# Scatters with addition into a table of sums, every shared batch ahead of the experts, one copy to the output

### What does this kernel compute?

```python
topk_w, topk_idx = jax.lax.top_k(scores, K)               # 3072 tokens, K = 2 of 8 experts
topk_w = topk_w / (topk_w.sum(-1, keepdims=True) + 1e-20)
capacity = math.ceil(1.25 * N * K / E)                    # 960 rows for each expert
keep = (pos_tok < capacity).reshape(N, K)
topk_w = topk_w * keep
eo = einsum('nei,ehi->neh', silu(g) * u, we_down)         # an expert's row of 256 numbers
y  = einsum('neh,ne->nh', eo, comb)                       # weighted sum of two expert rows
sh = silu(x @ ws_gate.T) * (x @ ws_up.T) @ ws_down.T      # shared expert, all tokens
h  = h + y + sh
```

### Which lines change?

The table of 6144 zeroed rows (`expert_out`) becomes a table of sums of 1 + 3072 + 960 rows (`sums`), which isn't zeroed: SyncE writes H with the shared expert's result into it, batch by batch. The marks of a token row also carry its two weights. ScalarE's copy of a unit out of PSUM becomes four copies, each with a per-row factor. GpSimd's scatters add into the table (`compute_op=ALU.add`), and the scatters of one expert wait until all those of the expert before have landed. Slots without a token get rows of their own behind the sums. GpSimd works out rows and factors of the next expert between the two units of this one. The shared expert's batch 7 stands ahead of the experts; `combine`, the gathers and the stores from H are gone, and SyncE copies the sums to the output, memory to memory.

```diff
-SH_FIRST = 7
+SH_FIRST = B
-ROWS = TOPK * TOK
+ROWS = 1 + TOK + CAP
...
-            for rows in (xs, eo):
+            for rows in (xs,):
...
+        for k in range(TOPK):
+            V.tensor_tensor(col(wgt[k]), col(top[k]), col(den), ALU.mult).then_inc(weighed, 1)
...
-        link(V.tensor_tensor(w, col(top[k]), col(den), ALU.mult))
-        link(V.tensor_tensor(w, w, kp, ALU.mult))
...
-    for c, x in ((D, rt["home"]), (D + 1, rt["who"][0])):
+    for c, x in ((D, rt["home"]), (D + 1, rt["who"][0]), (D + 2, rt["wgt"][0]), (D + 3, rt["wgt"][1])):
...
                     sp.wait_ge(turned, 2 * e - 2)
                     sp.wait_ge(out_found, e - 1)
+                    sp.wait_ge(parts_found, 2 * e - 2)
                 sp.dma_start(xin[q][:], xs_rows[e]).then_inc(xin_loaded[q], 16)
+
+            def begin_sums(b):
+                sp.wait_ge(rows_read, job_s(b) + 1)
+                sp.dma_start(sum_rows[b], H[:, b * TB:(b + 1) * TB, :]).then_inc(begun, 16)
 
             sp.wait_ge(sh_lo, 2)
             load_weights(1, 1, False)
+            for b in range(IN_DRAIN + 1):
+                begin_sums(b)
             for q in range(4):
                 sp.wait_ge(scat[q], 16 * TB * TOPK * (B // 4))
             load_tokens(0, 0, False)
             load_tokens(1, 1, False)
+            for b in range(IN_DRAIN + 1, B):
+                begin_sums(b)
...
             for q in range(2):
                 sp.wait_ge(y_stored[q], 16 * XT * (UNITS // 2))
             for b in range(B):
-                sp.dma_start(rows_of[b].rearrange("p t k d -> p (t k d)"), eo_rows[b]).then_inc(gath[b], 16)
-            for b in range(B):
-                sp.wait_ge(comb, TB * TOPK * (b + 1))
-                sp.dma_start(out[b].rearrange("(t p) d -> p t d", p=P), H[:, b * TB:(b + 1) * TB, :]).then_inc(stored, 16)
+                sp.dma_start(out[b], sums[1 + b * SEQ:1 + (b + 1) * SEQ, :]).then_inc(stored, 16)
...
+            def find(e):
+                q = e % 2
+                marks = lambda c: xin[q][:, :, c]
+                pool.wait_ge(xin_loaded[q], 16 * (e // 2 + 1))
+                G.tensor_scalar(empty[:, q, :], marks(D), 0.0, None, ALU.is_equal).then_inc(empty_found, 1)
+                G.tensor_scalar(is_first[:, q, :], marks(D + 1), float(NE - e), None, ALU.is_equal).then_inc(order_found, 1)
+                pool.wait_ge(empty_found, e + 1)
+                G.tensor_tensor(aside[:, q, :], empty[:, q, :], spare[:], ALU.mult).then_inc(aside_found, 1)
+                pool.wait_ge(order_found, e + 1)
+                G.tensor_scalar(is_second[:, q, :], is_first[:, q, :], -1.0, 1.0, ALU.mult, ALU.add).then_inc(other_found, 1)
+                G.tensor_tensor(share0[:, q, :], is_first[:, q, :], marks(D + 2), ALU.mult).then_inc(parts_found, 1)
+                pool.wait_ge(aside_found, e + 1)
+                G.tensor_tensor(row[:, q, :], aside[:, q, :], marks(D), ALU.add).then_inc(row_found, 1)
+                pool.wait_ge(other_found, e + 1)
+                G.tensor_tensor(share1[:, q, :], is_second[:, q, :], marks(D + 3), ALU.mult).then_inc(parts_found, 1)
+                pool.wait_ge(row_found, e + 1)
+                if e >= 2:
+                    for h in range(2):
+                        pool.wait_ge(y_stored[h], 16 * XT * (e - 1))
+                G.tensor_copy(out_row[:, q, :], row[:, q, :]).then_inc(out_found, 1)
+                pool.wait_ge(parts_found, 2 * e + 2)
+                G.tensor_tensor(share[:, q, :], share0[:, q, :], share1[:, q, :], ALU.add).then_inc(share_found, 1)
+
+            def add_rows(e, h):
+                u = 2 * e + h
+                pool.wait_ge(rows_read, job_e(0, u) + 1)
+                for t in range(XT):
+                    G.indirect_dma_start(
+                        out=sums[:, :], out_offset=bass.IndirectOffsetOnAxis(ap=out_row[:, e % 2, h * XT + t:h * XT + t + 1], axis=0),
+                        in_=y_out[h][:, t, :], in_offset=None, bounds_check=ROWS - 1, oob_is_err=True, compute_op=ALU.add).then_inc(y_stored[h], 16)
+
+            find(0)
+            pool.wait_ge(begun, 16 * B)
             for e in range(NE):
...
                 pool.wait_ge(out_found, e + 1)
...
-                        G.indirect_dma_start(
-                            out=eo[:, :], out_offset=bass.IndirectOffsetOnAxis(ap=out_row[:, e, h * XT + t:h * XT + t + 1], axis=0),
-                            in_=y_out[h][:, t, :], in_offset=None, bounds_check=ROWS - 1, oob_is_err=False).then_inc(y_stored[h], 16)
+                if e:
+                    for h in range(2):
+                        pool.wait_ge(y_stored[h], 16 * XT * e)
+                add_rows(e, 0)
+                if e + 1 < NE:
+                    find(e + 1)
+                add_rows(e, 1)
...
                 act.wait_ge(y_stored[r % 2], (i * 2 + r // 2) * (16 * XT))
-                A.activation(y_out[r % 2][:].rearrange("p t d -> p (t d)"), rowsO[0:XP, 0:XT * D], ACT.Copy).then_inc(rows_read, 1)
+                act.wait_ge(share_found, expert(i, r) + 1)
+                for t in range(XT):
+                    a = A.activation(y_out[r % 2][:, t, :], rowsO[0:XP, t * D:(t + 1) * D], ACT.Copy,
+                                     scale=share[:, xin_of(r), r % 2 * XT + t:r % 2 * XT + t + 1])
+                a.then_inc(rows_read, 1)
```

More of the change, by code:

```diff
@@ L62, with ssm_phase @@
 assert XT * XP == HALF and 2 * HALF == CAP
-def ssm_phase(nc, io, scratch, per, xs, eo):
+def ssm_phase(nc, io, scratch, per, xs):
     with ExitStack() as ctx:
@@ L496, in attention @@
         masks_made, route_step, r_exp, prefix = sem("masks_made"), sem("route_first"), sem("r_exp_first"), sem("prefix_first")
-        counted = per["counted"]
+        counted, weighed = per["counted"], sem("weighed_first")
         routed, z_rows = per["routed"], per["z_rows"]
@@ L538, in gpsimd @@
                             pattern=[[1, P]], channel_multiplier=-1).then_inc(masks_made, 1)
-            G.iota(rt["home_i"][:], pattern=[[2 * TB * P, B], [2, TB]], base=-OUT_OF_RANGE, channel_multiplier=2 * TB).then_inc(homes_made, 1)
+            G.iota(rt["home_i"][:], pattern=[[SEQ, B], [P, TB]], base=1, channel_multiplier=1).then_inc(homes_made, 1)
             pool.wait_ge(homes_made, 1)
@@ L543, in gpsimd @@
             for x in ring:
-                G.memset(x[:, :, :, D + 2:XW], 0.0).then_inc(homes_made, 1)
+                G.memset(x[:, :, :, D + 4:XW], 0.0).then_inc(homes_made, 1)
             for f in range(B):
@@ L644, in link @@
                 dve.wait_ge(route_step, links[0])
-            scores, shares, best, weights, place = router(V, dve, link, rt, 0, ROUTED_FIRST * TB, psX[:, 1, :], r_exp, counted, prefix)
+            scores, shares, best, weights, place = router(V, dve, link, rt, 0, ROUTED_FIRST * TB, psX[:, 1, :], r_exp, counted, weighed, prefix)
             def step(j):
@@ L888, in scalar @@
             act.wait_ge(homes_made, 4)
-            act.wait_ge(counted, 1)
+            act.wait_ge(weighed, TOPK)
             z_staging(0)
@@ L1116, in route_buffers, with router @@
         ring=[sb(f"ring{q}", [P, TB, TOPK, XW]) for q in range(2)])
-def router(V, dve, link, rt, t0, t1, ps, exp_done, counted, prefix):
+def router(V, dve, link, rt, t0, t1, ps, exp_done, counted, weighed, prefix):
     n = t1 - t0
@@ L1163, in weights @@
         link(V.reciprocal(col(den), col(den)))
+        for k in range(TOPK):
+            V.tensor_tensor(col(wgt[k]), col(top[k]), col(den), ALU.mult).then_inc(weighed, 1)
     def place(k):
         dve.wait_ge(prefix, 1)
-        p, kp, w = col(pos[k]), col(keep[k]), col(wgt[k])
+        p, kp = col(pos[k]), col(keep[k])
         link(V.tensor_tensor(tmp, oh[k], ps[:, 0:n * NE].rearrange("p (t e) -> p t e", e=NE), ALU.mult))
@@ L1237, with experts @@
     add: Callable = None
-def experts(nc, io, per, xs, eo, out, sem, ps):
+def experts(nc, io, per, xs, sums, out, sem, ps):
     H, zT, ident, raw, rt = per["H"], per["zT"], per["ident"], per["raw"], per["route"]
     rz, nmz, ring, scat = per["rz"], per["nmz"], rt["ring"], per["scattered"]
-    slot_in, wgt = rt["slot_in"], rt["wgt"]
+    slot_in = rt["slot_in"]
     with ExitStack() as ctx:
@@ L1273, in experts @@
         xin = [sb(f"xin{q}", [XP, 2 * XT, XW]) for q in range(2)]
-        first = sb("first", [XP, NE, 2 * XT])
-        row = sb("row", [XP, NE, 2 * XT])
-        out_row = sb("out_row", [XP, NE, 2 * XT], U32)
+        spare_i = sb("spare_i", [XP, 2 * XT], I32)
+        spare = sb("spare", [XP, 2 * XT])
+        out_row = sb("out_row", [XP, 2, 2 * XT], U32)
+        empty, aside, row, is_first, is_second, share0, share1, share = (
+            sb(n, [XP, 2, 2 * XT]) for n in ("empty", "aside", "row", "is_first", "is_second", "share0", "share1", "share"))
         y_out = [sb(f"y_out{q}", [XP, XT, D]) for q in range(2)]
[L1279 to L1282, removed]
         ex_loaded = [sem(f"ex_loaded{q}") for q in range(2)]
         ex_hi, ex_lo = sem("ex_hi"), sem("ex_lo")
```

(41 more changed lines are left out.)

### What did one profiled run look like?

One profiled execution on the slowest core, in us unless ns is written; L12 is line 12 of the kernel. 1 busy time (PEld: TensorE's weight loads), 2 busy tenths in 40 slices (PEclk: granted clock), 3 DMA queues, 4 the chain that ended last, 5 costly groups with the idle time before them and its releaser, 6 DMA issues.

```text
span 625.2 us, 11862 instructions
## 1 busy us (share of the span) xinstructions
PE 484.3 (77%) x4596; PEld 459.7 (74%) x4596; DVE 431.2 (69%) x1106; ACT 299.2 (48%) x537; POOL 143.7 (23%) x169
## 2 busy tenths in 40 slices
PE   0024451557999999999998899999999999999930
PEld 0023440457899999999998899999998888889930
DVE  4999872566789879788688656554755655556367
ACT  1611212544787786786893745543343344343300
POOL 1000001100000000000001764361045655546600
PEclk9999999857999999999996889999999999999985
DMA  5997315315021030220001321128426544651188
GB/s 132 415 419 265 90 37 168 48 14 169 9 26 18 10 25 10 18 26 2 0 2 61 107 99 55 55 82 164 110 91 170 114 117 114 162 121 52 48 329 277
DMA packets 39194, 66.13 MB, mean 106 GB/s; under 512 B 13940, under 2 KB 30968, under 8 KB 38888
## 3 DMA queue, kind: packets, MB, share of 16 engines
q1 hardware_dynamic: 29496, 49.29, 25.4%
q0 software_dynamic: 8576, 16.01, 11.3%
q10 hardware_dynamic: 1072, 0.15, 0.1%
HBM read 32.69 MB, written 34.44 MB: 107 GB/s over the span
## 4 chain that ended last, share of the span: by engine, by line
PE 46%; DMA 10%; DVE 9%; issue 7%; POOL 6%; ACT 4%; POOLq 0%; SPq 0%; DVEq 0%; ACTq 0%
DMA xin<-expert_rows 7%; PE blocks L934 7%; PE blocks L936 6%; PE blocks L935 6%; POOL expert_out L1396 5%; PE blocks L1675 4%; PE blocks L1676 3%; PE blocks L1677 3%; DVE H L1471 2%; PE turn L923 2%; PE rows L1700 2%; PE rows L1702 2%; PE rows L1701 2%; PE rows L929 2%; PE turn L1728 2%
## 5 line engine op out<-in xcount | busy, mean ns | idle before, releaser
L1396 POOL DMA_INDIRECT expert_out<-y_out,out_row x64 | 73.4, 1147 | 80.5 <-ACT y_out L1599 63.5
L372 PE MATMUL psK<-pw_re,l 64*32 64x64 f32 x896 | 26.5, 310 | 64.7 <-DVE pw_im L319 38.5
L1217 POOL DMA_INDIRECT expert_rows<-ring,slot_in x48 | 49.6, 1034 | 102.1 <-DVEq L731 68.6
L1577 ACT ACTIVATE silu_g<-blocks 128x384 f32<-128x384 f32 (+1 forms) x64 | 33.9, 530 | 71.9 <-PE blocks L1677 71.9
L372 PEld LDWEIGHTS psK<-pw_re,l 64*32 64x32 f32 x896 | 18.1, 140 | 67.3 <-issue 67.3
L1675 PE MATMUL blocks<-job_x_hi,ex_w 128*128 128x480 f32 x128 | 49.9, 390 | 0.0
L934 PE MATMUL blocks<-h_hi,w 128*128 128x384 f32 x128 | 45.2, 353 | 5.0 <-DVE w L591 4.5
L1677 PE MATMUL blocks<-job_x_hi,ex_w 128*128 128x480 f32 x128 | 48.9, 382 | 0.0
L1676 PE MATMUL blocks<-job_x_lo,ex_w 128*128 128x480 f32 x128 | 48.7, 380 | 0.0
L1675 PE MATMUL blocks<-job_x_hi,sh_w 128*128 128x384 f32 x128 | 45.6, 356 | 2.2 <-DVE act_a L1426 2.2
L549 POOL DMA_DIRECT2D H<-in_ln_bias x8 | 10.5, 1313 | 158.3 <-ACT xn L765 158.3
(11 more groups left out here) (234 smaller groups left out, 1501.3 us busy)
## 6 DMA issues: line engine op xcount, KB each, us to landing
expert_rows<-H SPq DMA_DIRECT2D x10, 816.0 KB, 17.9
xin<-expert_rows SPq DMA_DIRECT2D x8, 1020.0 KB, 7.8
raw<-in_ex_w SPq DMA_DIRECT2D x8, 768.0 KB, 9.5
expert_out<-H SPq DMA_DIRECT2D x7, 816.0 KB, 22.4
H<-in_ln_bias POOLq DMA_DIRECT2D x8, 384.0 KB, 7.4
out<-H SPq DMA_DIRECT2D x8, 384.0 KB, 6.5
raw<-in_raw_w SPq DMA_DIRECT2D x1, 2304.0 KB, 10.9
raw<-expert_out SPq DMA_DIRECT2D x3, 768.0 KB, 10.3
```

What stands on the lines that cost most here:

```text
L372: mm = pe.matmul(psK[32 * j:32 * j + 32, half, k % 4, g * NB:(g + 1) * NB], l4[o][r, slot, col].rearrange("p c a -> p (c a)"), (pw_re, pw_ ...
L1217: G.indirect_dma_start(out=xs[:, :], out_offset=bass.IndirectOffsetOnAxis(ap=slot_in[:, k, b * TB + t:b * TB + t + 1], axis=0), in_=z_stag ...
L1396: G.indirect_dma_start(out=eo[:, :], out_offset=bass.IndirectOffsetOnAxis(ap=out_row[:, e, h * XT + t:h * XT + t + 1], axis=0), in_=y_out[ ...
L1577: A.activation(silu_g[par][:, 0:w], psGU[:, 2 * par, 0:w], ACT.Silu).then_inc(silu_ready, 1)
```

### What were the times without the change?

| | |
|---|---|
| median of 3 runs (lowest, highest) | 625.76 us (625.49, 628.75) |
| profiled execution, its own time | 626.97 us |
| its span | 625.2 us |
| mean granted clock of TensorE, share of full speed | 0.952 |
| busy: TensorE, VectorE, ScalarE, GpSimd | 484.3, 431.2, 299.2, 143.7 us |
| scatters of expert results (L1396) | 64, together 73.4 us busy |
| bytes moved by DMA | 66.13 MB |

### Faster or slower?

The kernel now needs 3.8% more time.

The changed kernel takes 650.55 us (median of 4 runs, 650.21 to 651.41); the kernel before, run beside it, 626.87 (median of 4 runs, 625.49 to 628.75). The ratio is 1.0378, 95% interval 1.0343 to 1.0412: slower by 3.8%, about 24 us. The profiled execution has a span of 648.7 us, 23.5 more than before.

A forecast was written before the change was run, and what follows sets the result against it. TensorE bounds the expert stage, DMA and VectorE the tail. Unit 14's copy ends at 583.4 + 14.2 - 5 + 0.7 = 593.3, last landing 607, span 619, program 620.5, with GpSimd's lag 621 us; range 611 to 636.

The forecast's parts named there:

- GpSimd keeps up: GpSimd's cycle per expert: eight issues of 1.3 us, 1.4 more, about 3 of search, landing wait; 17.3 against TensorE's 18.5.
- An addition lands 1.5 us later than a plain write: Behind unit 14's copy: 12.2 us to the last landing, with 1.5 more allowed for addition, so landed at 607.
- The way to the other side: Expert stage: additions landing 3 us later make GpSimd's cycle 20.3 us, adding 13 to the tail, about 635; slower 0.26.
- Loads of token rows start earlier, and TensorE's idle of about 1 us per expert goes: Expert stage: earlier search starts token loads some 9 us sooner and removes TensorE's idle, 5 us over the experts.
- Batch 7 in front puts its 14.2 us ahead of the last units: Before the experts: moving the shared expert's batch 7 there puts 14.2 us of TensorE work before the last units.
- ScalarE's four copies cost 0.7 us more than the one: ScalarE's copy of a unit out of PSUM: four copies cost perhaps 0.7 us more than one.
- Copy from table to output, 11.5 us with latency, then the span's end: Tail: copying 3.15 MB at 333 GB/s takes 9.5 us, 11.5 with latency, so the span ends near 619.
- Less zeroing saves nothing, since VectorE bounds that stage: Start of the kernel: zeroing 6.3 MB less saves nothing, because VectorE bounds that stage.

### Why was the prediction wrong?

The main cause of the measured outcome: GpSimd's turn per expert became longer than TensorE's. The eight additions of an expert, the search, and the wait until they have landed take 21.7 us on average, where TensorE, when nothing holds it up, hands over an expert every 17.4, and nothing overlaps the lag at the end. The chain of scatters, from the start of the first to the end of the last, took 167.1 us against 137.3 before. Taking the addition away (scatters that overwrite, so that the sums are lost) shortened it to 133.6 us and the program to 614.97; taking only the wait between experts away (a second table for the odd ones, out of the output) shortened it to 139.7 us and the program to 622.83. The kernel before took 626.43 us beside them. Either is enough, because what costs is the excess of the sum over TensorE's turn: the cause is the two together. A second and smaller cause is the order: with the shared expert's batch 7 alone moved behind the experts again (its result left out), the program took 638.91 us, 11.6 less.

Point by point:

- **GpSimd keeps up: 17.3 us a turn against 18.5. This step failed.** It took eight issues at the old price of 1.3 us with the gap, a long one for 1.4 more, 3 of search and what is left of the 17.3, 2.5, for the wait. In the turn from 534.69 to 557.42, 22.7 us, the issues took 15.5 us, not 11.8, because an addition's issue lasts 1.60 us where the plain scatter's lasted 1.00; the search took 2.4; the wait took 4.8. So 3.7 us were missed in the issues and 2.3 in the wait, and 0.6 were to spare in the search. The 18.5 was too high as well: it still held TensorE's idle, which the same prediction took off elsewhere. Without it TensorE's turn was 17.8 us in the middle and 17.4 on average, so there was hardly any slack to begin with.
- **An addition lands 1.5 us later than a plain write: a little less, 1.1.** The median landing was 3.9 us against 2.8 with overwriting scatters. But the wait is long with plain writes too: 24.9 us in all against 28.5. It is the wait for landings that was priced too low, and addition adds little to it.
- **The way to the other side** had the mechanism, a turn of GpSimd longer than TensorE's, and gave it 635 us for a turn of 20.3 against 18.5, a lag of 1.8 us seven times over. It priced the landing alone, and that amply (3 us more make the wait 5.5, where 4.8 were measured); the issues stayed at the old size, and the upper end of the range was 636. With the measured 21.7 against 17.4 the lag is 4.3 us a turn, 30 over seven turns, which on the forecast of 621 makes 651 (an estimate). That it comes so near the measured 650.55 is partly luck: the last expert's eight issues took another 4.7 us more than overwriting ones (15.0 against 10.3), and the shorter zeroing at the start gave back 3.7.
- **Loads of token rows start earlier, and TensorE's idle of about 1 us per expert goes: true where GpSimd keeps up.** With overwriting scatters TensorE didn't wait for token rows, was busy without a gap from 453 to 583 us, and the program took 614.97 us, 6 below the forecast of 621. In the changed kernel the search stands in GpSimd's late queue, and TensorE waits 5.3 us for token rows and 12.0 for y_out.
- **Batch 7 in front puts its 14.2 us ahead of the last units: right in kind, 12.9 measured.** With this batch alone moved back behind the experts the first scatter started at 453.6 us instead of 466.5, and the program took 638.91 us, 11.6 less. In the kernel before, the batch ran under the last scatters.
- **ScalarE's four copies cost 0.7 us more than the one: about right.** They took 1.57 us, the one took 1.02.
- **Copy from table to output, 11.5 us with latency, then the span's end: nearly right.** From 636.0 to 648.7 there are 12.7 us.
- **Less zeroing saves nothing, since VectorE bounds that stage: wrong.** Writing 6.3 MB fewer let the stores of the state-space rows start at 49.3 us instead of 58.6, and the next stage's load at 97.5 instead of 101.2. With the zeroing put back alone the load started at 101.2 and the kernel took 655.03 us. VectorE was busy 14.10 of the 15 us from 47 to 62 before and 14.79 after, so it had not been full.

Why the wait between experts is there at all: each expert's scatters may add to rows that the expert before is still adding to. The Trainium skill, "DMA: Bandwidth & Descriptors", section "Rules for kernel authors", says that an accumulating DMA reads its destination and writes it later, that another write landing in between is lost, and that one must wait for the earlier DMA's semaphore. No run here shows a lost addition: the one kernel that added without that wait had two tables.

The Trainium skill, "DMA: Bandwidth & Descriptors", section "Anatomy of one DMA — SWDGE (gpsimd) path", fits 2.0 us plus the bytes at 436 GB/s for one DMA issued from GpSimd; by it these 120 rows of 1 KB would take 2.3 us, an estimate. The plain scatters' median of 2.8 us is near it; the additions' 3.9 is above.

What stays open is why the wait for a landing was 4.6 to 5.0 us for the first experts of the changed kernel and 3.1 to 3.3 for the last three (3.5 to 5.0 and 2.6 with overwriting scatters). The later experts have no loads of token rows and weights beside them, which fits, but it wasn't tried. Open too is what two tables are worth in a kernel with the right result: the program of 622.83 us left out the joining of the tables.

### What carries over to other kernels?

Ordering between groups of scatters turns their landing into time of the issuing engine. Add up that engine's whole turn, with the issue priced for the operation that will be used, and compare it with the turn of the engine that feeds it; as long as it is shorter, the wait is free, and behind that point every microsecond of excess is paid once per group. Work that ran under the last stores isn't free to move forward, even if the busiest engine's total stays the same.

### What did the runs show of the hardware?

- GpSimd's issue of an indirect scatter of 120 rows of 1 KB took 1.60 us with addition and 1.03 without (medians), and the additions made 14720 packets in its queue where plain scatters of the same rows made 8576: 96 more for each of the 64, with the bytes at 17.64 MB in both.
- The search's first instruction on GpSimd, 120 x 8 numbers, took 0.85 us behind an addition and 0.27 behind a plain scatter. That the issue's work reaches into it is a guess.
- A copy of 3.15 MB from memory to memory in eight pieces was issued from 636.0 us and the span ended at 648.7; the share of busy DMA engines in that stretch was 0.72.
- TensorE's granted clock was 1.00 while it worked without gaps, 0.91, 0.91 and 0.89 in three of the stretches with its new stalls (510 to 529, 548 to 567 and 567 to 583 us), and 0.50, the level of 1.2 GHz, in the 30 us at the end in which it did nothing.
